# Layer norm of a transformer block: statistics in two halves, normalisation one iteration later

## Chip, cores and metric

The kernel runs on all 8 cores of one Trainium2 chip. Each core computes 1,024 tokens, with no exchange between cores. The metric is the device time of the slowest core, in microseconds (us).

## The reference, cut to what matters

```python
xn = layernorm(x)                        # 4 x 2048 tokens of 2048 features, fp32, no affine
q, k, v = xn @ Wq.T, xn @ Wk.T, xn @ Wv.T    # 16 query heads, 4 key/value heads of 128
q, k = rope(q), rope(k)
qf, kf = elu(q) + 1, elu(k) + 1
# causal linear attention: state += k v^T, z += k, out = (q state) / (q z + eps)
attn = out @ Wo.T
# mixture of 8 experts (top 2 of softmax(xn @ router_w.T)) plus a shared expert with a sigmoid gate
return x + attn + routed(xn) + sigmoid(xn @ shared_gate_w) * shared(xn)
```

## The kernel before

A core owns half of a sequence (the "main" tokens, 1,024). Its attention state begins with the sum over the first half, so every core also normalises and projects the first half of its sequence (the "prefix" tokens, 1,024) and multiplies the result by 0 or 1 (PMASK). Tokens are worked in 8 chunks of 128 (`TCH`). After the norms come the prefix keys and values, then main queries, keys and values, attention, the output projection, and 12 feed-forward units, which fill the time from about 1,100 us to the end.

The order on each engine is the order in which the Python program adds operations (`p.add`). Every engine executes its own list strictly in order. A wait is put in where an operation reads or overwrites what another engine or a DMA wrote; an operation that depends on an earlier one of its own engine gets a drain. A load is issued from the list of the engine named: prefix chunks from ScalarE (ACT), main chunks and small constants from SyncE (SP), weights from GpSimd (POOL).

The norm stage is the loop in lines 530 to 545. Names that matter:

- `xpre_dma(pc)` (L524) loads prefix chunk pc, 1 MB, into one of three slots of WA. The main chunks of x lie whole in OA, loaded by SP after the constants MASK, ID32, IDB, RMAT, ONESB and PMASK, which wait for each other because they all write the buffer `b_const`.
- `ln_stats` (L296) computes mean and 1/std of a chunk: a sum (DVE reduce, L300, for a main chunk; ACT pass, L304, for a prefix chunk), the sum of squares (ACT pass, L307), five tiny DVE operations (L312 to L321), and ln and exp on ACT (L326, L328). L307 writes the same small buffer as L300, so it waits for it.
- `ln_norm` (L332) subtracts and multiplies on DVE (L339), then transposes 16 blocks of 128x128 on TensorE (PE, L350) in four groups over two PSUM banks, emptied by DVE (L360) and ACT (L361). A main chunk is also kept in fp32 (L372 on DVE, L373 on ACT).
- `emit_main_norm` (L505) is `ln_norm` of a main chunk, then 32 fp32 PE instructions for the router logits (L513) and their copy by DVE (L520).

Iteration pc before: `ln_norm` of prefix chunk pc-1, the load of prefix chunk pc+2, `ln_stats` of prefix chunk pc, `ln_stats` of main chunk pc, `emit_main_norm` of main chunk pc-2. The first PE instruction after the loop is the prefix key projection (L439); its weights and the cos/sin tables are POOL loads that wait for WA slots and for the buffer TRASH, which the ACT passes write.

Of the kernel before, what the change touches and what calls it, by code (L numbers as in the profile page):

```python
# [12 lines left out]
B, S, DM = 4, 2048, 2048  # L13
H, KVH, HD = 16, 4, 128
NT = 1024
TCH = NT // 128
# [142 lines left out]
def build_program(debug=False):  # L159
# [45 lines left out]
    OA = nc.alloc_sbuf_tensor("OA", [128, TCH * DM], F32)  # L205
# [36 lines left out]
    b_oa = [Buf("oa%d" % i) for i in range(TCH)]  # L242
# [14 lines left out]
    b_stat = [Buf("stat%d" % i) for i in range(16)]  # L257
# [9 lines left out]
    def wa_bufs(c0, c1):  # L267
        return b_wa[c0 // 512: (c1 + 511) // 512]

    def u_bufs(byte0, byte1):  # L270
        return b_u[byte0 // 2048: (byte1 + 2047) // 2048]
# [4 lines left out]
    def dma(eng, dst_ap, src_ap, reads=(), writes=(), deps=(), tag=""):  # L276
        return p.add(eng, lambda e, d=dst_ap, s=src_ap: e.dma_start(d, s),  # L277
                     reads=reads, writes=writes, deps=deps, kind="dma", tag=tag)
# [14 lines left out]
    p.add("vector", lambda e, a=ones_ap: e.memset(a, 1.0), writes=[b_vt], tag="vtones")  # L293
    p.add("vector", lambda e: e.memset(STS32[:, :], 0.0), writes=b_sts32, tag="sts0")

    def ln_stats(uid, idx, src_ap, src_bufs, sum_eng="vector"):  # L296
        st = idx * 8
        sb = b_stat[idx]
        if sum_eng == "vector":
            p.add("vector", lambda e, s=src_ap, st=st: e.reduce_sum(  # L300
                STAT[:, st:st + 1], s, axis=AX.X),
                reads=src_bufs, writes=[sb], tag="lnsum%s" % uid)
        else:
            p.add("scalar", lambda e, s=src_ap, st=st: e.activation(  # L304
                TRASH[:, :], s, AF.Copy, accum_out=STAT[:, st:st + 1]),
                reads=src_bufs, writes=[sb, b_trash], tag="lnsum%s" % uid)
        p.add("scalar", lambda e, s=src_ap, st=st: e.activation(  # L307
            TRASH[:, :], s, AF.Square, accum_out=STAT[:, st + 1:st + 2]),
            reads=src_bufs, writes=[sb, b_trash], tag="lnsq%s" % uid)

        def stats(e, st=st):
            e.tensor_scalar(STAT[:, st + 2:st + 3], STAT[:, st:st + 1], 1.0 / DM, None, ALU.mult)  # L312
            e.tensor_scalar(STAT[:, st + 4:st + 5], STAT[:, st + 1:st + 2], 1.0 / DM, None, ALU.mult)
            e.drain()
            e.tensor_tensor(STAT[:, st + 3:st + 4], STAT[:, st + 2:st + 3],
                            STAT[:, st + 2:st + 3], ALU.mult)
            e.drain()
            e.tensor_tensor(STAT[:, st + 4:st + 5], STAT[:, st + 4:st + 5],
                            STAT[:, st + 3:st + 4], ALU.subtract)
            e.drain()  # L320
            return e.tensor_scalar(STAT[:, st + 4:st + 5], STAT[:, st + 4:st + 5],  # L321
                                   LN_EPS, None, ALU.add)
        p.add("vector", stats, reads=[sb], writes=[sb], tag="lnstat%s" % uid)

        def rstd(e, st=st):
            e.activation(STAT[:, st + 7:st + 8], STAT[:, st + 4:st + 5], AF.Ln)  # L326
            e.drain()
            return e.activation(STAT[:, st + 6:st + 7], STAT[:, st + 7:st + 8],  # L328
                                AF.Exp, scale=-0.5)
        p.add("scalar", rstd, reads=[sb], writes=[sb], tag="lnrstd%s" % uid)  # L330
# [171 lines left out]
    WA32 = WA.bitcast(F32)  # L502
    main_norms = []

    def emit_main_norm(ct):  # L505
        ln_norm("m_%d" % ct, 8 + ct, OA[:, ct * DM:(ct + 1) * DM], [b_oa[ct]], ct % 2,
                XN, [b_xn] * 16, keep32=True)
        oslot = 1 - ct % 2

        def rmm32(e, oslot=oslot):  # L510
            ins = None
            for ic in range(ICH):
                ins = e.matmul(PS[4][:, 0:NE],  # L513
                               U[:, oslot * 2048 + ic * 128: oslot * 2048 + (ic + 1) * 128],
                               RT32[:, ic * NE:(ic + 1) * NE], start=(ic == 0), stop=(ic == ICH - 1))
            return ins
        p.add("tensor", rmm32, reads=u_bufs(oslot * 8192, (oslot + 1) * 8192) + [b_rt],
              writes=[b_ps[4]], tag="rmm%d" % ct)

        p.add("vector", lambda e, ct=ct: e.tensor_copy(LG[:, ct * NE:(ct + 1) * NE],  # L520
                                                       PS[4][:, 0:NE]),
              reads=[b_ps[4]], writes=[b_lg], tag="lgstash%d" % ct)

    def xpre_dma(pc):  # L524
        xsl = pc % 3
        dma("scalar", WA32[:, xsl * 2048:(xsl + 1) * 2048], d_xp[pc * 128:(pc + 1) * 128, :],
            writes=wa_bufs(xsl * 4096, (xsl + 1) * 4096), tag="xpre%d" % pc)
    xpre_dma(0)
    xpre_dma(1)
    for pc in range(TCH + 2):  # L530
        if 1 <= pc <= TCH:
            qc = pc - 1
            xsl = qc % 3
            xs_ap = WA32[:, xsl * 2048:(xsl + 1) * 2048]
            ln_norm("p_%d" % qc, qc, xs_ap, wa_bufs(xsl * 4096, (xsl + 1) * 4096),
                    0, A1, b_a1, xs=xs_ap, xr_b=wa_bufs(xsl * 4096, (xsl + 1) * 4096))
        if pc + 2 < TCH:
            xpre_dma(pc + 2)
        if pc < TCH:
            xsl = pc % 3  # L540
            ln_stats("p_%d" % pc, pc, WA32[:, xsl * 2048:(xsl + 1) * 2048],
                     wa_bufs(xsl * 4096, (xsl + 1) * 4096), sum_eng="scalar")
            ln_stats("m_%d" % pc, 8 + pc, OA[:, pc * DM:(pc + 1) * DM], [b_oa[pc]])
        if pc >= 2:
            emit_main_norm(pc - 2)

    def g3(t, col):
        return bass.AP(t, col, [[t.shape[1], 128], [NE, TCH], [1, NE]])
# [40 lines left out]
    def drip_main_stats(oc):  # L589
        for ct in (2 * oc, 2 * oc + 1):  # L590
            if ct < TCH:
                ln_stats("m_%d" % ct, 8 + ct, OA[:, ct * DM:(ct + 1) * DM], [b_oa[ct]])
# [334 lines left out]
def _get_nc(debug=False):  # L927
    if debug not in _cached:
        _cached[debug] = build_program(debug)
    return _cached[debug]  # L930
# [79 lines left out]
```

## Time and profile before

| | |
|---|---|
| Time, median of 3 runs (lowest to highest) | 3640.73 us (3640.73 to 3801.4) |
| Profiled execution, its own time | 3640.74 us |
| Its span, slowest core (core 3) | 3638.9 us |
| Spans of the 8 cores | 3632.3 to 3638.9 us |
| PE busy | 3307.4 us, 91% of the span |
| DVE / ACT / POOL busy | 755.7 / 388.0 / 397.4 us |
| Last norm operation (router logits of main chunk 7 copied) | starts at 284.15 us |

The span runs from the first to the last instruction of one core; the time of the run is 1.8 us longer than the slowest span. In a timeline row the columns are: start in us, duration in us, engine, line, operation, what is written and what is read, shapes, count; in brackets the idle time of the engine just before it and what ended that. In a windows row they are: the stretch, its length, busy us and instruction count of PE, PEld (PE's weight load), DVE, ACT and POOL, the clock granted to TensorE as a share of 2.4 GHz, the busy share of the DMA engines, and GB/s.

### The profile page before, as it was taken

The page shows a single profiled execution, that of the slowest core. Times are in us where ns is not written, and L with a number is a line of the kernel's source. Part 1 is how long each engine was busy: PE and PEld are TensorE (multiplying, and loading weights), DVE is VectorE, ACT ScalarE, POOL GpSimd, SP SyncE. Part 2 cuts the span into 40 slices and gives each one's busy share as a digit, 9 for nine tenths or more (in the row PEclk, how much of TensorE's full clock was granted, in tenths as well). Part 3 has the DMA queues.
Part 4 walks back from the last instruction along what each step waited for, and adds up shares of the span by engine and source line. Part 5 has one row for each costly group of instructions (what it writes and reads, how often), then busy time and mean ns, then how long its engine had stood idle before and what let it go on. Part 6 is the DMA issues. An engine that isn't in the chain of part 4 may idle for free.

```text
span 3638.9 us, 39158 instructions; the slowest of 8 cores (3632.3 to 3638.9 us)
## 1 busy us (share of the span) xinstructions
PE 3307.4 (91%) x15536; PEld 1560.8 (43%) x15536; DVE 755.7 (21%) x1526; ACT 388.0 (11%) x709; POOL 397.4 (11%) x365
## 2 busy tenths in 40 slices
PE   2457886489999999999999999999999999999998
PEld 2343333344444444444444444444444444444443
DVE  2333444421021121211202112121020111201102
ACT  2321332310000000000000000000000000000000
POOL 0000110001111101011010110111101111011110
PEclk7558997589999999999999999999999999999999
DMA  4114563015877758567676666766668676686674
GB/s 153 35 18 52 47 58 48 1 30 56 78 99 87 69 79 81 67 81 69 86 77 72 79 66 91 71 77 79 62 88 77 72 83 60 87 81 66 83 67 124
DMA packets 678657, 259.68 MB, mean 71 GB/s; under 512 B 596688, under 2 KB 674896, under 8 KB 675408
## 3 DMA queue, kind: packets, MB, share of 16 engines
q0 software_dynamic: 674448, 231.83, 58.1%
q1 hardware_dynamic: 2880, 16.98, 1.4%
q10 hardware_dynamic: 1152, 8.39, 0.7%
q8 instruction: 127, 2.08, 0.2%
q14 instruction: 50, 0.41, 0.0%
HBM read 480.58 MB, written 8.39 MB: 134 GB/s over the span
## 4 chain that ended last, share of the span: by engine, by line
PE 89%; DVE 3%; ACT 3%; issue 2%; DMA 2%; DVEq 0%; ACTq 0%; SPq 0%; POOLq 0%
PE ps L818 25%; PE ps L870 25%; PE ps L832 25%; PE ps L439 3%; PE ps L718 3%; PE ps L466 2%; PE ps L513 2%; PE ps L350 1%; ACT TRASH L307 1%; PE ps L655 1%; DMA WA<-wqT 1%; DVE STAT L300 1%; PE pt L681 0%; PE ps L387 0%; PE ps L658 0%
## 5 line engine op out<-in xcount | busy, mean ns | idle before, releaser
L818 PE MATMUL ps<-XN,WA 128*128 128x512 bf16 x4224 | 957.1, 380 | 1.4 <-DMA WA<-wg 1.4
L832 PE MATMUL ps<-XN,WA 128*128 128x512 bf16 x4224 | 954.8, 379 | 0.0
L870 PE MATMUL ps<-U,A 128*128 128x512 bf16 x4224 | 913.6, 379 | 11.3 <-DVE A L847 11.3
L870 PEld LDWEIGHTS ps<-U,A 128*128 128x128 bf16 x4224 | 412.4, 98 | 512.5 <-issue 16.9
L818 PEld LDWEIGHTS ps<-XN,WA 128*128 128x128 bf16 x4224 | 413.8, 98 | 501.4 <-issue 4.7
L832 PEld LDWEIGHTS ps<-XN,WA 128*128 128x128 bf16 x4224 | 413.4, 98 | 498.3
L847 DVE TENSOR_TENSOR A<-GS,ps 128x512 bf16<-128x512 f32 x264 | 181.4, 687 | 1645.8 <-PE ps L832 1645.8
L843 ACT ACTIVATE GS<-ps 128x512 f32<-128x512 f32 x264 | 157.7, 597 | 2506.0 <-PE ps L818 2506.0
L888 DVE SCALAR_TENSOR_TENSOR OA<-ps,CMB,OA 128x512 f32<-128x512 f32 x256 | 180.4, 746 | 442.0 <-PE ps L870 442.0
L277 POOL DMA_DIRECT2D WA<-wg x88 | 100.5, 1142 | 853.2 <-PE ps L818 816.6
L439 PE MATMUL ps<-XN,WA 128*128 128x512 bf16 x640 | 147.3, 386 | 2.6 <-DMA WA<-wqT 2.4
L888 DVE SCALAR_TENSOR_TENSOR OA<-ps,SIG,OA 128x512 f32<-128x512 f32 x128 | 90.2, 746 | 221.0 <-PE ps L870 221.0
L277 POOL DMA_DIRECT2D WA<-wu x88 | 100.6, 1144 | 182.5 <-PE ps L832 182.5
L350 PE MATMUL ps<-ID,U 128*128 128x128 f32 x128 | 32.9, 425 | 88.3 <-DVE U L339 80.1
L439 PEld LDWEIGHTS ps<-XN,WA 128*128 128x128 bf16 x640 | 62.7, 99 | 80.3 <-issue 11.7
L277 POOL DMA_DIRECT2D WA<-swg x44 | 50.3, 1142 | 424.7 <-PE ps L818 424.7
L277 POOL DMA_DIRECT2D U<-wd x32 | 33.9, 1061 | 543.8 <-PE ps L870 527.3
L350 PE MATMUL ps<-ID,WA 128*128 128x128 f32 x128 | 30.8, 420 | 62.5 <-DVE WA L339 61.4
L655 PE MATMUL ps<-VT,AM 128*128 128x129 bf16 x128 | 35.3, 276 | 54.3 <-ACT A L671 34.0
L513 PE MATMUL ps<-RT,U 128*128 128x8 f32 x256 | 55.7, 361 | 13.8 <-DVE U L372 13.8
L350 PEld LDWEIGHTS ps<-ID,U 128*128 128x128 f32 x128 | 24.0, 220 | 96.8 <-issue 96.8
L513 PEld LDWEIGHTS ps<-RT,U 128*128 128x128 f32 x256 | 55.2, 332 | 16.8 <-issue 16.8
(115 smaller groups left out, 1201.5 us busy)
## 6 DMA issues: line engine op xcount, KB each, us to landing
WA<-wg POOLq DMA_DIRECT2D x88, 512.0 KB, 7.9
WA<-wu POOLq DMA_DIRECT2D x88, 512.0 KB, 7.5
U<-wd POOLq DMA_DIRECT2D x32, 1408.0 KB, 11.5
WA<-swg POOLq DMA_DIRECT2D x44, 512.0 KB, 9.1
WA<-swu POOLq DMA_DIRECT2D x44, 512.0 KB, 8.8
U<-swd POOLq DMA_DIRECT2D x16, 1408.0 KB, 11.5
WA<-x_prefix ACTq DMA_DIRECT2D x8, 1024.0 KB, 6.9
OA<-x_main SPq DMA_DIRECT2D x8, 1024.0 KB, 17.0
```

The source lines that it names most:

```text
L277: return p.add(eng, lambda e, d=dst_ap, s=src_ap: e.dma_start(d, s), reads=reads, writes=writes, deps=deps, kind="dma", tag=tag)
L350: ins = e.transpose(PS[bank][:, k * 128:(k + 1) * 128], x[:, ic * 128:(ic + 1) * 128], ID32[:, :])
L439: ins = e.matmul(PS[bank][:, :], WA[:, wbase + ic * 128: wbase + (ic + 1) * 128], srcT[:, ic * NT + tt * 512: ic * NT + tt * 512 + 512], s ...
L466: ins = e.matmul(PS[bank][:, :], srcT[:, ic * NT + ct * 128: ic * NT + ct * 128 + 128], WA[:, 4096 + ic * 512: 4096 + (ic + 1) * 512], sta ...
L513: ins = e.matmul(PS[4][:, 0:NE], U[:, oslot * 2048 + ic * 128: oslot * 2048 + (ic + 1) * 128], RT32[:, ic * NE:(ic + 1) * NE], start=(ic = ...
L718: ins = e.matmul(PS[pair[k]][:, :], A1[:, cc * NT + ct * 128: cc * NT + ct * 128 + 128], sl_t[:, cc * 512:(cc + 1) * 512], start=(cc == 0) ...
L818: ins = e.matmul(PS[bg][:, :], WA[:, gbase + ic * 128: gbase + (ic + 1) * 128], XN[:, ic * NT + tt * 512: ic * NT + tt * 512 + 512], start ...
L832: ins = e.matmul(PS[bu][:, :], WA[:, ubase + ic * 128: ubase + (ic + 1) * 128], XN[:, ic * NT + tt * 512: ic * NT + tt * 512 + 512], start ...
L843: p.add("scalar", lambda e, gsl=gsl, bg=bg: e.activation(GS[:, gsl * 512:(gsl + 1) * 512], PS[bg][:, :], AF.Silu), reads=[b_ps[bg]], write ...
L847: p.add("vector", lambda e, h2=hslice, gsl=gsl, bu=bu: e.tensor_tensor(h2, GS[:, gsl * 512:(gsl + 1) * 512], PS[bu][:, :], ALU.mult), read ...
L870: ins = e.matmul(PS[pair[kk]][:, :], A1[:, i * NT + ct * 128: i * NT + ct * 128 + 128], UB[:, dbase + i * 512: dbase + (i + 1) * 512], sta ...
L888: e.scalar_tensor_tensor(o, PS[pair[kk]][:, :], sap, o, ALU.mult, ALU.add),
```

## The change

`ln_stats` is cut in two. `ln_statsA` holds the two sums (L300 or L304, and L307). `ln_statsB` holds the five DVE operations and ln/exp. In iteration pc the order becomes: `ln_norm` of prefix chunk pc-2, `emit_main_norm` of main chunk pc-2, load of prefix chunk pc+1 (from pc = 1 on), `ln_statsA` of prefix and of main chunk pc, `ln_statsB` of prefix and of main chunk pc-1. No operation is added or removed; two prefix chunks instead of three are loaded ahead of the first statistics.

```diff
-    def ln_stats(uid, idx, src_ap, src_bufs, sum_eng="vector"):
+    def ln_statsA(uid, idx, src_ap, src_bufs, sum_eng="vector"):
...
         p.add("scalar", lambda e, s=src_ap, st=st: e.activation(
             TRASH[:, :], s, AF.Square, accum_out=STAT[:, st + 1:st + 2]),
             reads=src_bufs, writes=[sb, b_trash], tag="lnsq%s" % uid)
+
+    def ln_statsB(uid, idx):
+        st = idx * 8
+        sb = b_stat[idx]
 
         def stats(e, st=st):
...
     xpre_dma(0)
     xpre_dma(1)
     for pc in range(TCH + 2):
-        if 1 <= pc <= TCH:
-            qc = pc - 1
+        if pc >= 2:
+            qc = pc - 2
             xsl = qc % 3
             xs_ap = WA32[:, xsl * 2048:(xsl + 1) * 2048]
             ln_norm("p_%d" % qc, qc, xs_ap, wa_bufs(xsl * 4096, (xsl + 1) * 4096),
                     0, A1, b_a1, xs=xs_ap, xr_b=wa_bufs(xsl * 4096, (xsl + 1) * 4096))
-        if pc + 2 < TCH:
-            xpre_dma(pc + 2)
+            emit_main_norm(qc)
+        if 1 <= pc and pc + 1 < TCH:
+            xpre_dma(pc + 1)
         if pc < TCH:
             xsl = pc % 3
-            ln_stats("p_%d" % pc, pc, WA32[:, xsl * 2048:(xsl + 1) * 2048],
-                     wa_bufs(xsl * 4096, (xsl + 1) * 4096), sum_eng="scalar")
-            ln_stats("m_%d" % pc, 8 + pc, OA[:, pc * DM:(pc + 1) * DM], [b_oa[pc]])
-        if pc >= 2:
-            emit_main_norm(pc - 2)
+            ln_statsA("p_%d" % pc, pc, WA32[:, xsl * 2048:(xsl + 1) * 2048],
+                      wa_bufs(xsl * 4096, (xsl + 1) * 4096), sum_eng="scalar")
+            ln_statsA("m_%d" % pc, 8 + pc, OA[:, pc * DM:(pc + 1) * DM], [b_oa[pc]])
+        if 1 <= pc <= TCH:
+            ln_statsB("p_%d" % (pc - 1), pc - 1)
+            ln_statsB("m_%d" % (pc - 1), 8 + pc - 1)
```

## Rows read from the trace of the kernel before

**Rows 1.** Windows of the whole span: columns as explained above

```profile
72.00:280.00 208.00, 107.86 (x462) 93.94 (x463) 66.33 (x120) 58.30 (x94) 3.36 (x4) 0.52 0.11 23
1100.00:3639.00 2539.00, 2517.24 (x11655) 1139.42 (x11653) 417.51 (x599) 144.72 (x243) 317.29 (x281) 1.00 0.69 78
```

**Rows 2.** Timeline of one full iteration, from one prefix norm to the next

```profile
118.45 1.34 DVE L339 TENSOR_SCALAR WA<-WA,STAT 128x2048 f32<-128x2048 f32 x1
...
124.73 1.91 ACT L304 ACTIVATE TRASH<-WA 128x2048 bf16<-128x2048 f32 x1
...
126.81 1.91 ACT L307 ACTIVATE TRASH<-WA 128x2048 bf16<-128x2048 f32 x1
...
129.78 2.29 DVE L300 TENSOR_REDUCE STAT<-OA 128x1 f32<-128x2048 f32 x1
...
132.16 1.91 ACT L307 ACTIVATE TRASH<-OA 128x2048 bf16<-128x2048 f32 x1 [1.76 <-DVE STAT L300]
...
134.26 0.15 DVE L312 TENSOR_SCALAR STAT<-STAT 128x1 f32<-128x1 f32 x1 [2.20 <-ACT TRASH L307]
...
135.09 1.34 DVE L339 TENSOR_SCALAR U<-OA,STAT 128x2048 f32<-128x2048 f32 x1
135.27 0.20 ACT L326 ACTIVATE STAT<-STAT 128x1 f32<-128x1 f32 x1 [1.11 <-DVE STAT L321]
135.54 0.20 ACT L328 ACTIVATE STAT<-STAT 128x1 f32<-128x1 f32 x1
...
136.58 1.94 PE L350 MATMUL ps<-ID,U 128*128 128x128 f32 x8 [12.66 <-DVE U L339]
...
150.52 0.17 DVE L520 COPY LG<-ps 128x8 f32<-128x8 f32 x1 [7.22 <-PE ps L513]
150.63 1.35 DVE L339 TENSOR_SCALAR WA<-WA,STAT 128x2048 f32<-128x2048 f32 x1
```

**Rows 3.** Timeline of the last prefix norm and last two main norms, without statistics

```profile
247.44 1.34 DVE L339 TENSOR_SCALAR WA<-WA,STAT 128x2048 f32<-128x2048 f32 x1
...
252.76 1.34 DVE L339 TENSOR_SCALAR U<-OA,STAT 128x2048 f32<-128x2048 f32 x1
...
261.11 6.96 PE L513 MATMUL ps<-RT,U 128*128 128x8 f32 x32 [1.72 <-DVE U L372]
268.18 0.17 DVE L520 COPY LG<-ps 128x8 f32<-128x8 f32 x1 [7.22 <-PE ps L513]
...
283.89 15.86 PE L439 MATMUL ps<-A,WA 128*128 128x512 bf16 x64
284.15 0.17 DVE L520 COPY LG<-ps 128x8 f32<-128x8 f32 x1 [7.22 <-PE ps L513]
```

**Rows 4.** Chain that ended last, first 37 us: start us, us, what

```profile
7.00 8.30 DMA ID<-id
...
24.38 7.15 DMA OA<-x_main
31.62 2.30 DVE STAT L300
34.00 2.01 ACT TRASH L307 x2
```

**Rows 5.** DMA issues: written and read, count, size, us to landing; last row whole span

```profile
WA<-x_prefix ACTq DMA_DIRECT2D x1, 1024.0 KB, 4.9
...
RT<-rtT SPq DMA_DIRECT2D x1, 64.0 KB, 3.5
...
WA<-wkT POOLq DMA_DIRECT2D x8, 512.0 KB, 8.0
```

**Rows 6.** Windows near the start, of a full iteration, and of the last norms

```profile
7.50:10.00 2.50, 0.00 (x0) 0.00 (x0) 0.00 (x0) 0.55 (x1) 0.00 (x0) 1.00 0.98 331
37.50:40.00 2.50, 1.53 (x8) 1.56 (x8) 1.16 (x2) 0.09 (x1) 0.00 (x0) 1.00 1.02 328
...
118.00:150.00 32.00, 14.79 (x65) 12.85 (x65) 10.46 (x20) 10.14 (x16) 0.00 (x0) 0.55 0.10 33
...
262.00:280.00 18.00, 13.11 (x59) 11.93 (x60) 4.28 (x6) 2.15 (x4) 0.00 (x0) 0.50 0.00 1
```

**Rows 7.** Timeline: ACT's table load, first transposes, and loads that POOL issues

```profile
9.45 1.28 ACT L304 ACT_TABLE_LOAD   x1 [9.45 <-DMA WA<-x_prefix]
...
38.47 3.81 PE L350 MATMUL ps<-ID,WA 128*128 128x128 f32 x16 [38.47 <-DVE WA L339]
...
231.52 0.53 POOL L277 DMA_DIRECT2D TRASH<-cosTp  x1 [203.08 <-ACT TRASH L307]
...
236.08 2.31 POOL L277 DMA_DIRECT2D WA<-wkT  x2
```

## Prediction: 3640.7 us becomes what?

> **What bounds the kernel now.** I began with the windows over the whole span, to see in which stretch TensorE (PE) is not the bound. From 1,100 us on PE is busy 2517 of 2539 us; in the norm stage, which holds all of the change, it is busy 108 of 208 us [rows 1]. So everything turns on the time at which the norm stage ends: the first projection matmul follows at 283.89 us, just before the last copy of router logits at 284.15 [rows 3].
>
> Next, the timeline of one iteration. From one prefix norm to the next it lasts 150.63 - 118.45 = 32.18 us [rows 2]. The reader is to see one thread of work, handed from engine to engine: prefix norm and transposes, two ACT passes, the reduce on DVE, a third ACT pass, the tiny DVE operations, the main norm. PE meanwhile idles 12.66 us before the main transposes, although the statistics that they need were ready two iterations ago: DVE, in order, stands in the statistics of chunk pc before it comes to the main norm of chunk pc-2.
>
> The timeline at the end of the stage gives what the same two norms take with no statistics between: from prefix norm at 247.44 to logits copy at 268.18, 20.74 us [rows 3]. This is a template of the new iteration. Last, the chain of the first 37 us: the small load of ID takes 8.30 us, the first main chunk is asked for at 24.38 and lands at 31.6, and the first main statistics follow [rows 4].
>
> **The change, part by part.** Nothing is added or removed; only order counts.
>
> *A full iteration (pc = 2 to 7, six of them).* The two norms of chunk pc-2 come first: 20.74 us to the logits copy [rows 3]. Under the router matmuls ACT is free after its last eviction, so the two passes over the prefix chunk, 2.08 us apart (124.73 to 126.81 [rows 2]), cost nothing. They would cost 4.2 us were that cover gone. What isn't covered is queued behind the logits copy on DVE: the reduce of main chunk pc starts 0.11 us after it (the distance of the next DVE operation at 150.52 and 150.63), ACT's pass over the main chunk starts 2.38 us after the reduce (129.78 to 132.16), and ends for its reader 2.10 us later (134.26) [rows 2]. `ln_statsB` of the prefix chunk pc-1 has its DVE part behind the reduce. Both blocks, 0.83 us each (134.26 to 135.09), fit beside ACT's 2.10 us pass and are free. ACT's ln and exp stand behind that pass and are not: 0.27 + 0.20 us (135.27 to 135.54, and its duration) and 0.10 us for the hand-over to DVE (as from the accumulator read of the pass to L312). Then the next prefix norm may start. The main chunk's ln/exp comes after, and is wanted only 5.3 us later (252.76 - 247.44 [rows 3]): free. The iteration: 20.74 + 0.11 + 2.38 + 2.10 + 0.57 = 25.90 us, for 32.18 now, so 6.3 us less. Its unknown is the seam between logits copy and next norm, 5.2 us; I hold 0.5 us either way possible, which is 3 us over six.
>
> *The start.* The first prefix norm now waits for the statistics of two chunks of each kind. With the main chunk landing as now, the reduce starts at 31.62 and ACT's pass at 34.00 [rows 4]; three more passes at 2.08 us (sum and squares of prefix 1, squares of main 1) end with 2.10 + 0.57: 34.00 + 3 x 2.08 + 2.67 = 42.91 us. The load of prefix chunk 2 is now issued behind the pass of main chunk 0 and no longer ahead of everything. ID lands 8.30 us after its issue [rows 4], where a load of the same size on free DMA engines takes 3.5 [rows 5]; it lies beside three prefix loads. One megabyte at the 331 GB/s of that stretch [rows 6] is 3.2 us, and all loads up to the first main chunk hang on ID one after another. The relief lies between 0 and 8.30 - 3.5 = 4.8 us; I take 3.2, since ID lands right as prefix traffic ends. First prefix norm: 42.91 - 3.2 = 39.7 us.
>
> The Trainium skill, DMA: Bandwidth & Descriptors, section "Queues, rings and completion order", says that each DMA engine takes turns packet by packet between the queues that have work. By that rule SP's small ID load would not wait out ACT's third prefix load, the relief would be near 0 and the time 3.2 us longer. The 8.30 us speak against it [rows 4].
>
> *The loads.* A prefix chunk is now asked for one iteration before its use instead of two. It lands in 4.9 us [rows 5] and has about 25.9 us: free. Chunk 2, asked for at about 33 us amid the main loads, is wanted at about 39.7 + 13 = 53 us, and may be 6 us later than that before the reduce is overtaken.
>
> *The end.* Iteration pc = 8 has no sums: 20.74 + 0.11 us, then both small DVE blocks, 1.66 us, under which ln/exp of prefix 7 fit: 22.5 us. The last iteration is 20.74 us to the logits copy. Together: 39.7 + 6 x 25.9 + 22.5 + 20.74 = 238.3 us, where it is 284.15 now [rows 3]: 45.8 us less.
>
> *Behind the stage.* POOL's cos table waits for the last ACT pass on TRASH (231.52) and the first weights are issued at 236.08 [rows 7]. In the new order that last pass starts at 39.7 + 5 x 25.9 + 23.2 = 192.4 and ends at 194.5, so weights are asked for near 201 (transposes of prefix 6 done) and land 8.0 us after [rows 5], near 210, well before 238. Everything later keeps its order and moves as a block.
>
> **Sum.** Against the profiled execution, 3640.74 us (span 3638.9): 3640.7 - 45.8 = 3594.9 us. The median of the runs shown is 3640.73, the same. That is 1.3% faster, inside the 2% that about marks what a measurement of this kernel can tell from no change.
>
> **Rivals.**
> *Clock.* PE does the norms at half clock, 1.2 GHz. With its 12.66 us hole gone, it may be granted 2.4 GHz. The transposes would gain next to nothing: eight took 1.94 us at half clock [rows 2], and the first sixteen 3.81 us [rows 7] in a window at full clock [rows 6], against 2 x 1.94 = 3.88. The eight router groups of 6.96 us could halve at most: 8 x 3.5 = 28 us, giving 3567 us, 2.0% faster. Against it: from 262 to 280 us PE is busy 13.1 of 18 us with no statistics between, denser than the new iteration (the same 14.8 us of work as now, in 25.9), and the clock stays at 0.50 [rows 6]. The Trainium skill, TensorE: Matmul & The Clock Gate, section "HAM oscillation — how this bites in real kernels", advises to restructure a loop so that PE never idles long and stays at full clock; by that rule this change would bring the 28 us. The trace does not bear it out at such density.
>
> *Tables.* ACT loaded a function table once, 1.28 us [rows 7], and alternates copy, square, ln and exp without another. If the new order made it reload for ln and again for copy in each of eight chunks, and each lay in the seam, it would cost 8 x 2 x 1.28 = 20.5 us: 3615 us. Against it: the old order alternates the same functions as often.
>
> *Slower.* The prefix load, asked for late, holds up ACT's passes and so ln/exp and the next norm. Place: L304. It costs nothing up to some 32 us from issue to landing (25.9 + 6); from there each further microsecond is paid by five chunks (3 to 7). The gain is gone at 32 + 45.8/5 = 41 us, and at 60 us the time would be 3594.9 + 5 x 28 = 3735, 2.6% slower. The rows show 4.9 us outside the initial burst, so this is remote.
>
> *Swallowed.* The projection is not ready: were its weights still to land at 236.08 + 8.0 = 244 us [rows 5, 7], 6 us of the gain would go: 3601. Against it: their releaser moves by 37 us.
>
> **Chances.** Forecast 0.88; clock 0.04; tables 0.02; slower 0.02; swallowed 0.04. The forecast's own range adds the start (-1.6, +3.2), the seams (3 either way) and the clock's switching in later stages, of the size of the spread between cores' spans, 6.6 us: 3584 to 3606. With the swallowed case and part of the others I give 3583 to 3610. Faster by over 2% 0.04, within 2% 0.94, slower 0.02.
>
> **What would show it.** In the changed profile: PE's idle before the main transposes falls from 12.66 to some 1.3 us, and its idle before the prefix transposes rises from 1.7 to about 6.8 us (the 5.2 us seam and the 1.5 us of the prefix norm); prefix norms 25.9 us apart; ACT's L326 of the prefix chunk right behind the L307 pass on OA; ID landing near 12 us after the start instead of 15; the last logits copy near 238 us; the granted clock at 0.5 until then; later stages the same length. A period of 30 us or more, or a last copy near 238 with a span that did not follow, would prove me wrong: the first in the seam, the second in taking the rest as a block.

## The result, and the profile after

| | before | after |
|---|---|---|
| Lowest time | 3640.32 us | 3593.68 us |
| Profiled execution, its own time | 3640.74 us | 3593.68 us |
| Ratio to before (95% interval) | 1 | 0.988 (0.9859 to 0.9901) |
| Spans of the 8 cores | 3632.3 to 3638.9 us | 3582.9 to 3592.1 us |
| First prefix norm starts (L339 / L343), mean of 8 cores | 36.0 us | 38.6 us |
| Last logits copy starts (L520 / L524), mean of 8 cores | 283.1 us | 234.7 us |
| From that copy to the end of the span, mean of 8 cores | 3352.9 us | 3353.5 us |

The medians over all ten executions are 3705.11 us before and 3740.72 us after, because five of the ten of either kernel took 3766 to 4229 us (in those of after the late cores had a mean granted clock of 0.787 to 0.885), and the ratio is taken over the others. By the ratio the changed kernel is 1.2% faster; the interval leaves out 1, and the change is within the 2% that the prediction set as "no change". The predicted 3594.9 us stands beside 3593.68 us, the lowest and profiled execution; the median of all ten, 3740.72 us, lies outside the predicted range of 3583 to 3610 us.

In the page of after, PE's share has grown by one point because the span has shrunk; its busy time is the same.

```profile
span 3592.1 us, 39155 instructions; the slowest of 8 cores (3582.9 to 3592.1 us)
## 1 busy us (share of the span) xinstructions
PE 3306.7 (92%) x15536; PEld 1559.7 (43%) x15536; DVE 755.1 (21%) x1526; ACT 386.5 (11%) x709; POOL 398.3 (11%) x365
```

The windows of after (columns as in the section on the profile before) answer to [rows 1]. From 72 us to about the end of the norms it is 166 us, where the same window was 208 us before. The long stretch behind, from 1,054 us on, is unchanged: PE is busy 2517 of 2538 us, where it was 2517 of 2539.

```profile
72.00:238.00 166.00, 99.92 (x437) 86.53 (x438) 63.97 (x130) 55.86 (x94) 4.41 (x4) 0.53 0.16 35
...
1054.00:3592.00 2538.00, 2517.07 (x11654) 1139.33 (x11652) 417.55 (x599) 144.74 (x243) 317.25 (x281) 1.00 0.68 78
```

The timeline of one full iteration of after, on core 7, answers to [rows 2] and [rows 3]:

```profile
90.82 1.35 DVE L343 TENSOR_SCALAR WA<-WA,STAT 128x2048 f32<-128x2048 f32 x1 [0.92 <-ACT STAT L332]
...
92.31 3.97 PE L354 MATMUL ps<-ID,WA 128*128 128x128 f32 x16 [6.55 <-DVE WA L343]
...
96.15 1.34 DVE L343 TENSOR_SCALAR U<-OA,STAT 128x2048 f32<-128x2048 f32 x1
...
97.63 1.94 PE L354 MATMUL ps<-ID,U 128*128 128x128 f32 x8 [1.34 <-DVE U L343]
...
103.62 1.91 ACT L304 ACTIVATE TRASH<-WA 128x2048 bf16<-128x2048 f32 x1
...
104.50 6.97 PE L517 MATMUL ps<-RT,U 128*128 128x8 f32 x32 [1.73 <-DVE U L376]
...
111.57 0.17 DVE L524 COPY LG<-ps 128x8 f32<-128x8 f32 x1 [7.22 <-PE ps L517]
111.67 2.29 DVE L300 TENSOR_REDUCE STAT<-OA 128x1 f32<-128x2048 f32 x1
...
114.05 1.91 ACT L307 ACTIVATE TRASH<-OA 128x2048 bf16<-128x2048 f32 x1 [6.34 <-DVE STAT L300]
...
115.96 0.19 ACT L330 ACTIVATE STAT<-STAT 128x1 f32<-128x1 f32 x1
116.21 0.20 ACT L332 ACTIVATE STAT<-STAT 128x1 f32<-128x1 f32 x1
...
116.52 1.35 DVE L343 TENSOR_SCALAR WA<-WA,STAT 128x2048 f32<-128x2048 f32 x1 [0.92 <-ACT STAT L332]
```

The hole of 12.66 us ahead of the main transposes is 1.34 us. What is left of it stands as 6.55 us ahead of the prefix transposes: reduce, ACT's pass, ln and exp, norm, one after another behind the logits copy. Before, PE idled 1.70 us there:

```profile
119.94 3.97 PE L350 MATMUL ps<-ID,WA 128*128 128x128 f32 x16 [1.70 <-DVE WA L339]
```

So the two waits were 14.36 us together (12.66 and 1.70) and are 7.89 us now (1.34 and 6.55); the difference is the 6.48 us by which the iteration went from 32.18 to 25.70 us. From norm to copy it is 20.75 us, and the seam from copy to next norm is 4.95 us. The prefix passes (103.62) run under the router matmuls, as forecast.

### The profile page after: what moved, and what is told of

Read it like the earlier page. It is cut to its first block, busy times and chain, and to the rows that moved or that the text cites. A ratio compares the mean times of both kernels' runs of the same rounds, so it can differ in the third digit from the quotient of the medians.

```text
span 3592.1 us, 39155 instructions; the slowest of 8 cores (3582.9 to 3592.1 us)
## 1 busy us (share of the span) xinstructions
PE 3306.7 (92%) x15536; PEld 1559.7 (43%) x15536; DVE 755.1 (21%) x1526; ACT 386.5 (11%) x709; POOL 398.3 (11%) x365
## 3 DMA queue, kind: packets, MB, share of 16 engines
q8 instruction: 127, 2.08, 0.2%
## 4 chain that ended last, share of the span: by engine, by line
PE 90%; DVE 3%; ACT 2%; issue 2%; DMA 2%; ACTq 1%; DVEq 0%; SPq 0%; POOLq 0%
PE ps L824 25%; PE ps L876 25%; PE ps L838 25%; PE ps L443 4%; PE ps L724 3%; PE ps L470 2%; PE ps L517 2%; PE ps L354 1%; PE ps L661 1%; DVE STAT L300 0%; PE ps L391 0%; PE pt L687 0%; DMA WA<-wqT 0%; PE ps L664 0%; ACT A L677 0%
## 5 line engine op out<-in xcount | busy, mean ns | idle before, releaser
L354 PEld LDWEIGHTS ps<-ID,WA 128*128 128x128 f32 x128 | 24.9, 221 | 88.4 <-issue 88.3
L277 POOL DMA_DIRECT2D WA<-swu x44 | 50.3, 1143 | 92.5 <-PE ps L838 92.5
```

Source lines behind the costliest of these rows:

```text
L354: ins = e.transpose(PS[bank][:, k * 128:(k + 1) * 128], x[:, ic * 128:(ic + 1) * 128], ID32[:, :])
```

## The experiments

Each run is read by two numbers, as means over the 8 cores: start of the first prefix norm, and start of the last logits copy. Their difference is the norm stage proper.

| kernel | first norm | last copy | stage | copy to end | lowest time |
|---|---|---|---|---|---|
| before | 36.0 | 283.1 | 247.1 | 3352.9 | 3640.32 |
| after | 38.6 | 234.7 | 196.1 | 3353.5 | 3593.68 |
| e1, statistics whole | 41.0 | 239.5 | 198.4 | 3354.2 | 3598.99 |
| e10, one move only | 36.9 | 253.0 | 216.1 | 3352.6 | 3610.05 |
| e3, three loads | 41.7 | 237.8 | 196.2 | 3357.5 | 3611.87 |
| e9, before with two loads | 33.6 | 280.7 | 247.1 | 3354.4 | 3640.58 |
| e4, main squares twice | 43.3 | 251.4 | 208.2 | 3352.8 | 3609.19 |
| e5, prefix squares twice | 41.5 | 238.1 | 196.6 | 3353.7 | 3597.26 |
| e6, sums under the router | 39.3 | 204.6 | 165.3 | 3355.3 | 3564.53 |
| e7, no seam | 37.4 | 184.6 | 147.2 | 3355.2 | 3542.93 |
| e8, filler | 39.5 | 229.4 | 189.9 | 3358.4 | 3593.33 |

The column "copy to end" says that the program behind the norms moved as a block: it stays within 2.7 us in all but e3 and e8, while the last copy moves by up to 98.5 us. In e3 two cores needed 18 us more than the other six behind the copy; without those two it is 3352.9 us, and the time of 3611.87 us is theirs. In e8 all cores are longer, by 4.9 us in the mean. The times of e1, e3, e4, e5, e6 and e8 are one execution each, so the reading goes by the starts in the traces.

**Is it the order or the cut?** Theory: the gain is that statistics stand behind both norms and no longer between them. Rival: it comes from finishing them one iteration late.

```diff
--- after
             ln_statsA("m_%d" % pc, 8 + pc, OA[:, pc * DM:(pc + 1) * DM], [b_oa[pc]])
-        if 1 <= pc <= TCH:
-            ln_statsB("p_%d" % (pc - 1), pc - 1)
-            ln_statsB("m_%d" % (pc - 1), 8 + pc - 1)
+            ln_statsB("p_%d" % pc, pc)
+            ln_statsB("m_%d" % pc, 8 + pc)
```

> The changed kernel, but with the finishing half of the statistics (ln_statsB) of chunk pc directly behind its sums (ln_statsA) in the same iteration, so that only the order of the norms against the statistics is changed and nothing is split. Theory 'order' (the gain is that the statistics of the next chunk stand behind both norms and no longer between them): the seam on DVE grows only by the small DVE block of the main chunk, which now waits for ACT's pass: 0.11 + 2.38 + 2.10 + 0.83 = 5.4 us instead of 4.95, so prefix norms 26.2 us apart instead of 25.7, and iteration pc = 8, without statistics, shrinks by 1.7 us; the last logits copy of core 7 within 3 us of 236.4. Rival 'split' (the gain comes from finishing the statistics one iteration late, so that nobody waits for an ACT pass): the waits come back, prefix norms about 32 us apart, last copy near 275 us or later.

Measured: prefix norms 25.8 to 26.6 us apart on core 7 (20.9 in iteration pc = 8, which has no statistics), last copy there at 238.18 us; over the cores 239.5 against 234.7. Of the 48.4 us by which the last copy moved from before to after, the cut is worth 4.8, half of it at the start (41.0 against 38.6 us), where ACT's passes over chunk 1 now stand behind ln and exp of main chunk 0, and the first norm behind the small block of main chunk 1. The timeline shows the small change of seam: DVE waits for the pass once more (1.38 us), and no more.

```profile
117.13 0.15 DVE L316 TENSOR_SCALAR STAT<-STAT 128x1 f32<-128x1 f32 x1 [1.38 <-ACT TRASH L307]
...
118.00 1.35 DVE L343 TENSOR_SCALAR WA<-WA,STAT 128x2048 f32<-128x2048 f32 x1
```

The other way round, from before, with the one move:

```diff
--- before
+        if pc >= 2:
+            emit_main_norm(pc - 2)
         if pc + 2 < TCH:
             xpre_dma(pc + 2)
...
-        if pc >= 2:
-            emit_main_norm(pc - 2)
```

> The kernel before with one edit: emit_main_norm(pc-2) moved up, directly behind the prefix norm of chunk pc-1; statistics whole, three prefix chunks loaded ahead as before. Theory 'order': the iteration becomes 20.74 us for both norms plus a seam of 0.11 + 0.83 (small block of the prefix chunk) + 2.38 + 2.10 + 0.83 + handover = 6.3 us, 27.0 us in all; prefix norm 1 at 53.5 us as before, prefix norm 7 at 53.5 + 6 x 27.0 = 215.5, last logits copy at 215.5 + 20.85 + 15.43 = 251.8 us where before has 284.15: 32 us of the 47 us come from this one move. Rival 'split': no more than a few us are gained, last copy above 275 us.

The last copy came at 249.9 to 254.1 us, on core 3 at 250.46. Behind that copy four cores of this run needed 3387 to 3391 us and the other four 3352 to 3355, so its time, 3646.64 us, says nothing of the move, and the same kernel was timed once more:

> The same kernel as in the run of the one move alone (main norm directly behind the prefix norm, nothing else), here timed against the kernel before. Last logits copy at 250 to 252 us was seen; if the rest of the program follows as a block, the time is 3640.7 - 33 = 3608 us, ratio 0.991; if part of the 33 us is given back later, the ratio is above 0.994.

Measured: 3610.97 us (the median of four executions; 3608 forecast), ratio 0.9915 (0.9898 to 0.9933); the iteration of core 7 is 134.98 - 107.91 = 27.07 us, for a forecast of 27.0.

```profile
107.91 1.34 DVE L339 TENSOR_SCALAR WA<-WA,STAT 128x2048 f32<-128x2048 f32 x1
109.40 3.97 PE L350 MATMUL ps<-ID,WA 128*128 128x128 f32 x16 [7.92 <-DVE WA L339]
...
114.72 1.94 PE L350 MATMUL ps<-ID,U 128*128 128x128 f32 x8 [1.34 <-DVE U L339]
...
134.98 1.35 DVE L339 TENSOR_SCALAR WA<-WA,STAT 128x2048 f32<-128x2048 f32 x1
```

So of 48.4 us, 30.1 (283.1 - 253.0) are this one move; the stage proper shrank by 31.0 (247.1 - 216.1). Between this kernel and e1 lie 13.5 us (253.0 - 239.5): there the prefix norm is one chunk later too, so that prefix and main norm of the same chunk go together and no prefix norm at the beginning or main norm at the end goes alone, and the loads differ. No run parts the two directly. The loads alone are priced below at 2.4 to 3.1 us, so by difference some 10 to 11 us are left for the shift by one chunk; this is an estimate, not a run.

**The third load.**

```diff
--- after
     xpre_dma(1)
+    xpre_dma(2)
     for pc in range(TCH + 2):
...
-        if 1 <= pc and pc + 1 < TCH:
+        if 2 <= pc and pc + 1 < TCH:
```

> The changed kernel with prefix chunk 2 loaded ahead of the first statistics again, as before the change (three loads ahead, not two). Theory 'the third load holds up ID': ID lands at about 15.3 us instead of 12.1, the first main chunk is asked for at about 24.4 instead of 21.3, and the first prefix norm and everything behind it is 3.1 us later: last logits copy of core 7 at about 239.5 us. Rival 'the DMA engines take turns between the queues, so a small load does not wait out a large one of another queue, and the earlier start has another cause': ID lands near 12 us and the last copy stays near 236.4.

On core 7 ID lands 8.44 us after its issue instead of 5.35, and the last copy is at 239.53, as forecast; the stage keeps its length (196.2 against 196.1 us). The rival, by which ID lands near 12 us and the copy stays at 236.4, is out. The chain that ended last, start and length in us, first of e3:

```profile
7.12 8.44 DMA ID<-id
...
16.19 2.12 DMA IDB<-idb
```

and of after:

```profile
6.76 5.35 DMA ID<-id
...
12.75 2.19 DMA IDB<-idb
...
21.26 7.26 DMA OA<-x_main
```

From before, with the load of chunk pc+2 behind the statistics:

```diff
--- before
-        if pc + 2 < TCH:
-            xpre_dma(pc + 2)
         if pc < TCH:
...
             ln_stats("m_%d" % pc, 8 + pc, OA[:, pc * DM:(pc + 1) * DM], [b_oa[pc]])
+        if pc + 2 < TCH:
+            xpre_dma(pc + 2)
```

> The kernel before with one edit: the load of prefix chunk pc+2 is issued behind the statistics of chunk pc instead of ahead of them, so that two loads and not three go out at the start. Theory 'the third load holds up ID': IDB is asked for near 12.7 us instead of 15.6 to 15.9, the first main chunk near 21.2 instead of 24, the first prefix norm near 33 us instead of 35 to 37, and the rest follows with unchanged 32.2 us iterations: last logits copy near 280 us, 3 us earlier; this is the part of the gain that has nothing to do with the order of norms and statistics. Rival: the later prefix loads now come too late and the 3 us are lost again.

The first norm is 2.4 us earlier in the mean (33.6 against 36.0), and the stage keeps its 247.1 us. The time didn't follow: the slowest core's span is 3639.0 us, as before. The mean span did drop, 3636.1 to 3635.2, by less than the 2.4 us of the copy; the part behind the copy lasts 3350.6 to 3356.8 us from core to core in these two runs, a spread larger than the relief. So the relief is shown where it arises, in both directions, and is too small to show in the time of a program this long.

**Which work lies on the seam.** The pass over a chunk made twice, once for main and once for prefix chunks; the repetition computes the same sums again.

```diff
--- after, in ln_statsA
-        p.add("scalar", lambda e, s=src_ap, st=st: e.activation(
-            TRASH[:, :], s, AF.Square, accum_out=STAT[:, st + 1:st + 2]),
+        for rep in range(2 if sum_eng == "vector" else 1):     # e5: 1 and 2 exchanged
+            p.add("scalar", lambda e, s=src_ap, st=st: e.activation(
+                TRASH[:, :], s, AF.Square, accum_out=STAT[:, st + 1:st + 2]),
...
```

> The changed kernel with ACT's pass over each main chunk (L307, 2.08 us) made twice; the repetition writes the same values. Theory 'this pass lies on the seam between logits copy and next prefix norm': each of the six full iterations grows by 2.08 us (25.7 to 27.8), the start by two passes (chunks 0 and 1), 4.2 us: last logits copy at 236.4 + 12.5 + 4.2 = 253.1 us, and the span grows by the same 16.7 us. Rival 'the passes are hidden and something else (a load, TensorE) sets the iteration': under 4 us in all.

> The changed kernel with ACT's pass for the squares of each prefix chunk (L307, 2.08 us) made twice; the repetition writes the same values. Theory 'the prefix passes lie under the router matmuls': the six full iterations stay 25.2 to 25.7 us and only the start grows, by one pass: last logits copy of core 7 at 236.4 + 2.1 = 238.5 us. Rival 'it is ACT's total work that sets the iteration': the same 15 us or so as the doubled main pass cost.

On core 7 the last copy came at 251.87 us in e4 (253.1 forecast) and at 237.73 in e5 (238.5 forecast). The same instruction, 2.08 us from one to the next, costs 12.1 us of stage for the main chunks (208.2 - 196.1, so 2.0 per full iteration) and 0.5 us for the prefix chunks. Part of the price is hidden by the clock: in e4 the first eight main transposes of core 7 took 1.07 us in all six full iterations, in after in two of six (1.94 us in the others). Four of these iterations of e4 take 27.33 us, where after's with 1.07 us take 25.24 to 25.26: 2.1 us, the whole pass (the other two take 27.63 and 27.64). The wait that absorbs it is to be seen in e5: ACT idles 4.26 us before the main pass, where in after it idled 6.34.

```profile
107.05 1.91 ACT L308 ACTIVATE TRASH<-WA 128x2048 bf16<-128x2048 f32 x1
...
109.13 1.91 ACT L308 ACTIVATE TRASH<-WA 128x2048 bf16<-128x2048 f32 x1
...
115.39 1.91 ACT L308 ACTIVATE TRASH<-OA 128x2048 bf16<-128x2048 f32 x1 [4.26 <-DVE STAT L300]
```

**Taking the seam away.** If the seam is all that separates 25.7 us from the 20.85 us of two norms (20.74 from norm to logits copy, and 0.11 to the next DVE operation), the logits copy has to go behind the statistics.

```diff
--- after (emit_logits_copy is the last p.add of emit_main_norm, on its own)
             ln_statsB("m_%d" % (pc - 1), 8 + pc - 1)
+        if pc >= 2:
+            emit_logits_copy(pc - 2)
```

> The changed kernel with one operation moved: the copy of the router logits (waiting for the router matmuls, 7.2 us) is placed behind the statistics of the iteration, no longer ahead of them, so that reduce, ACT pass, small operations and ln/exp run while TensorE does the router matmuls. Theory 'what is left of the iteration over 20.85 us is the seam': prefix norms 20.85 us apart instead of 25.7 in all iterations, 22.6 us in the one before last also 20.85; last logits copy of core 7 at 39.9 + 7 x 20.85 + 20.74 = 206.6 us, time 29.8 us less, 3564 us. Rival 'DVE or ACT is too full for that': ACT's evictions and passes push the norms, iteration above 23 us.

Measured: 3564.53 us (one execution), prefix norms 20.9 and later 20.5 us apart; last copy of core 7 at 206.46, for a forecast of 206.6. TensorE's longest idle time in an iteration of core 7 is now 1.78 us, before the prefix transposes:

```profile
124.13 0.17 DVE L525 COPY LG<-ps 128x8 f32<-128x8 f32 x1 [3.03 <-PE ps L517]
124.30 1.35 DVE L343 TENSOR_SCALAR WA<-WA,STAT 128x2048 f32<-128x2048 f32 x1
...
125.80 3.97 PE L354 MATMUL ps<-ID,WA 128*128 128x128 f32 x16 [1.78 <-DVE WA L343]
```

One step further, the normalisation itself goes ahead of the wait (`part` cuts `ln_norm` into its DVE operation and the rest):

```diff
--- e6
+            if qc >= 1:
+                emit_logits_copy(qc - 1)
+            main_part(qc, "norm")
+            prefix_part(qc, "rest")
+            main_part(qc, "rest")
+            emit_router(qc)
...
+            sumsA_p(pc)
+        if 1 <= pc <= TCH:
+            ln_statsB("p_%d" % (pc - 1), pc - 1)
+            ln_statsB("m_%d" % (pc - 1), 8 + pc - 1)
+        if pc < TCH:
+            sumsA_m(pc)
+        if 1 <= pc <= TCH:
+            prefix_part(pc - 1, "norm")
+    emit_logits_copy(TCH - 1)
```

> As the kernel with the logits copy behind the statistics, and further: the finishing half for chunk pc-1 ahead of the sums of the main chunk pc, the prefix norm on DVE of the next chunk and then the logits copy and the main norm on DVE ahead of the transposes' evictions, so that TensorE finds both normalised chunks ready when the router matmuls end. Theory: iteration of 7.0 us router, some 4.4 us prefix transposes and 6.9 us main transposes, 18.3 us; first prefix transposes at 39.2 us, last logits copy at about 186 us, 50 us before the changed kernel's; time about 3543 us, ratio to before 0.973. Rival 'the two PSUM banks and their evictions set the norms': main norm first on DVE delays the eviction of the prefix transposes by what it wins, iteration 19.5 to 20.9 us, time 3553 to 3564 us.

Measured: ratio 0.973 (0.9715 to 0.9746), lowest time 3542.93 us: the quickest kernel of the study, 50 us below after, as forecast (about 3543 us). Logits copies are 18.2 to 18.4 us apart on core 7, the last at 183.44 (about 186 forecast). In the timeline the prefix transposes need no releaser any more, and the main norm runs beside them:

```profile
91.60 1.95 PE L357 MATMUL ps<-ID,WA 128*128 128x128 f32 x8
91.86 0.17 DVE L536 COPY LG<-ps 128x8 f32<-128x8 f32 x1 [2.04 <-PE ps L528]
92.19 1.35 DVE L344 TENSOR_SCALAR U<-OA,STAT 128x2048 f32<-128x2048 f32 x1 [0.16 <-issue]
...
96.31 1.94 PE L357 MATMUL ps<-ID,U 128*128 128x128 f32 x8
...
103.18 6.97 PE L528 MATMUL ps<-RT,U 128*128 128x8 f32 x32 [1.73 <-DVE U L379]
```

**The clock.** The prediction had a rival by which full clock would be worth up to 28 us. To see what it is worth, TensorE's idle time was filled; the filler's results go nowhere.

```diff
--- after, in emit_main_norm behind the router matmuls
+        def filler(e):
+            ins = None
+            for _ in range(60):
+                ins = e.matmul(PS[5][:, 0:128], IDB[:, :], IDB[:, :], start=True, stop=True)
+            return ins
+        p.add("tensor", filler, reads=[b_const], writes=[b_ps[5]], tag="fill%d" % ct)
```

> The changed kernel with 60 more bf16 matmuls of 128x128 on constants behind each router group, into a PSUM bank that nothing reads; at half clock (0.107 us each, from 0.427 us for 512 columns) they are 6.4 us and fill TensorE's 6.55 us of idle time between router group and next prefix transposes. They compute nothing that is used. Theory 'transposes and router matmuls run at half clock because TensorE idles in every iteration, and would gain from the full one': the granted clock rises to 1.00 in the norm stage, eight transposes take 1.07 us instead of 1.94 us and a router group 3.5 us instead of 6.97: iterations shorter by about 0.5 us for the transposes and 3.5 us for the router group, last copy near 236 - 8 x 4 = 204 us. Rival 'fp32 router matmuls are bound by their weight loads and not by the clock': clock up, router group still 6.9 us, at most 0.5 to 1 us per iteration won. Rival 'the filler doesn't lift the clock': last copy at 236.4 to 239 us, clock 0.5.

The answer is in two views of core 7, windows and timeline. The granted clock came back to 1.00 at the end of the filler, and there eight transposes took 1.07 us instead of 1.94. It had fallen to 0.50 again before the next router group began, among the main transposes, where TensorE idles 1.76, 1.29 and 1.72 us between its groups (the transposes at 117.56 took 1.06 us for eight, those at 119.91 took 1.08 us for four, which in e7 take 0.63 at full clock). It then stayed at 0.50 through the group, although TensorE was busy without a gap (6.82 of 6.82 us), and through most of the filler.

```profile
99.64:106.46 6.82, 6.82 (x32) 6.82 (x33) 0.00 (x0) 3.13 (x4) 0.00 (x0) 0.50 0.34 137
106.46:113.00 6.54, 6.31 (x61) 6.13 (x61) 4.91 (x13) 2.59 (x6) 0.00 (x0) 0.55 0.00 0
113.10:119.00 5.90, 3.19 (x24) 2.57 (x24) 3.33 (x4) 1.17 (x2) 0.00 (x0) 1.00 0.00 0
```

```profile
99.64 6.97 PE L517 MATMUL ps<-RT,U 128*128 128x8 f32 x32 [1.73 <-DVE U L376]
106.46 6.31 PE L527 MATMUL ps<-IDB 128*128 128x128 bf16 x60
...
113.16 1.07 PE L354 MATMUL ps<-ID,WA 128*128 128x128 f32 x8 [0.39 <-DVE WA L343]
...
117.56 1.06 PE L354 MATMUL ps<-ID,U 128*128 128x128 f32 x8 [1.76 <-DVE U L343]
119.91 1.08 PE L354 MATMUL ps<-ID,U 128*128 128x128 f32 x4 [1.29 <-ACT U L377]
...
123.97 6.97 PE L517 MATMUL ps<-RT,U 128*128 128x8 f32 x32 [1.72 <-DVE U L376]
```

The stage shrank by 6.2 us (196.1 to 189.9), about 1.2 us for each of the later iterations. The time, 3593.33 us in one execution, stayed where it was: the part behind the copy was 4.9 us longer. Whether the filler causes that was not followed up.

In no run did a whole router group have full clock, but the trace of e7 holds one that began with it. On core 5 the granted clock was 1.00 for the first 0.38 us of the group at 47.89 us, then 0.50:

```profile
47.89 6.62 PE L528 MATMUL ps<-RT,U 128*128 128x8 f32 x32 [2.00 <-DVE U L379]
...
47.89:48.27 0.38, 0.38 (x4) 0.38 (x4) 0.25 (x2) 0.38 (x1) 0.00 (x0) 1.00 1.14 345
48.27:54.51 6.24, 6.24 (x31) 6.24 (x32) 4.40 (x9) 5.67 (x10) 0.00 (x0) 0.50 0.93 314
```

The group took 6.62 us and not 6.97: in 0.38 us at full clock TensorE did what takes 0.73 us at half. An estimate from this one case is that these matmuls take about half as long at full clock too, so that the prediction's 28 us was a fair price for a clock that was never granted.

The Trainium skill, TensorE: Matmul & The Clock Gate, section "HAM oscillation — how this bites in real kernels", advises not to let the PE idle. For the prefix transposes and the first eight main ones the trace agrees: with the hole behind the router group filled they ran at 2.4 GHz. For this stage as a whole it doesn't: e6 and e7 have no hole above about 2 us, and their norms ran mostly at half clock (e7, core 7, 60 to 110 us: 0.53; e6 by its durations, sixteen prefix transposes in 3.97 us). Whether the clock goes down there for the holes of 0.9 to 2 us that are left between the groups of transposes, or for what TensorE executes, no run parts: none fills these holes.

## Why the prediction was right or wrong, point by point

- **What failed: the range.** The mechanism and the gain came out as forecast, 47.1 us (3640.74 to 3593.68) for 45.8. The stated range of 3583 to 3610 us does not hold the median of all ten executions, 3740.72 us. The step that failed is the term for "the clock's switching in later stages", which was put at 6.6 us, the spread between the spans of the cores in one execution. It takes 3640.73 us, the median of three, as the level of every execution, although the highest of the three was 3801.4. From one execution to another the same kernel moved by 635 us (3593.68 to 4228.31 us), with the mean granted clock of its cores between 0.787 and 0.957. What lowers the clock in them no run shows; the kernel before has such executions too, up to 4225.48 us. The terms of the range as given also add up to 3607.7 us at the upper end (3594.9 + 3.2 + 3 + 6.6), not 3606; that decides nothing.
- **The full iteration.** Forecast 25.90 us, measured 25.70 or 25.24 (core 7: norms at 39.88, 65.58, 90.82, 116.52). The template of 20.74 us held to 0.01. The seam was 4.95 for 5.16: ACT's ln starts 1.91 us behind the start of the pass (114.05 to 115.96), while I had taken the 2.10 us after which another engine reads its result. This ln belongs to the chunk before and does not read the result of that pass.
- **The shorter iterations.** 25.24 instead of 25.70 comes from the clock. In those the first eight main transposes fall into a stretch at full clock, 1.07 us instead of 1.94, and 0.46 us arrive at the end: DVE's first eviction starts 0.74 us behind the first transpose instead of 1.19, and from there to the router group it is 5.68 us in both. I had left this out, on a wrong reading (below). On core 7 two of the six full iterations have it, 0.9 us together; the last iteration has it too, but its second DVE eviction of the prefix transposes came 0.35 us later than in the others, so only 0.1 us is left (20.65 us for 20.74).
- **The start.** Forecast 39.7 us, measured 39.88 on core 7 and 38.6 in the mean; relief by the missing load forecast 3.2, measured 3.1 both on after (41.7 against 38.6) and in ID's landing (8.44 against 5.35), 2.4 from before. The case weighed in the prediction, in which the queues take turns and the relief is near 0, did not come about: with one megabyte more on ACT's queue the 64 KB load of SP's landed 3.1 us later, about the 3.2 us that a megabyte takes at 331 GB/s. What the DMA engines do packet by packet no run here shows.
- **The end.** Last copy forecast at 238.3, measured at 236.40 on core 7. The move of before's slowest core to after's, 284.15 to 236.40, is 47.75 us, for a forecast of 45.8. Of the 2 us between them, 6 x 0.2 = 1.2 are the seams and 1.0 is the clock; 0.2 to 0.3 were given back at the start (39.88 for 39.7) and in iteration pc = 8 (22.57 for 22.5).
- **As a block.** Confirmed by the column "copy to end", within its spread. One detail took a bit back: the key projection met full clock later, so its first 64 matmuls took 16.69 us and not 15.86.
- **The clock rival** was rightly given a small chance (the full clock did not come), but with a wrong reading. The step that failed there is "the transposes would gain next to nothing". It compared 3.81 us for the first sixteen, in a window that shows clock 1.00 [rows 6, 7], with 2 x 1.94. The same contradiction is in after, where the windows up to the first recorded fall, near 74 us, all show 1.00: sixteen transposes at 67.07 us need the time of half clock, and eight at 72.38 that of full clock. Only behind that fall do clock and durations go together:

```profile
67.07 3.97 PE L354 MATMUL ps<-ID,WA 128*128 128x128 f32 x16 [6.55 <-DVE WA L343]
...
72.38 1.07 PE L354 MATMUL ps<-ID,U 128*128 128x128 f32 x8 [1.35 <-DVE U L343]
...
67.00:71.00 4.00, 3.84 (x16) 3.11 (x16) 1.40 (x3) 0.59 (x1) 0.00 (x0) 1.00 0.00 0
118.00:122.00 4.00, 3.88 (x16) 3.11 (x16) 1.45 (x3) 0.59 (x1) 0.00 (x0) 0.50 0.00 0
123.30:124.40 1.10, 1.07 (x8) 0.86 (x8) 0.33 (x1) 0.00 (x0) 0.00 (x0) 1.00 0.05 15
```

  Sixteen transposes fill 3.84 us of one window and 3.88 of the other, at 1.00 and at 0.50 by the record; eight at a 1.00 that can be believed need 1.07. The sign "the granted clock at 0.5 until then" was therefore wrong as well: short stretches at full clock came in after too, as at 123.30. The other half of that rival, 28 us from router groups, did not come: not even with the filler was the clock up for them. Nor was the condition of the rival met by this change: by the prediction's own sum PE would still idle 6.8 us in every iteration (6.55 measured). Only e6, e7 and e8 took that idle time away.
- **Tables, late loads, weights.** None came about: ACT still loads one table in the norm stage (at 9.51 us), the prefix chunks land in time, and the key weights are asked for at 199.26 us (forecast near 201), land within 9.4 us and are wanted at 236.

## What to carry to other kernels

On an engine that works its list in order, what matters is whose wait stands ahead of work that is ready. One call moved up seven lines was worth 30 us; cutting the statistics in two was worth 5. Look next for the copy that waits for the last matmul of a group, and put everything that is independent of it ahead: that gave another 50 us.

## What the runs showed of the hardware

- Up to its first recorded fall the granted clock reads 1.00 and says nothing: on core 7 of after 16 transposes at 67.07 us took 3.97 us, as at a recorded 0.50 (92.31), and 8 at 72.38 took 1.07 us. Durations decide.
- 32 fp32 matmuls of 128x8 keep TensorE busy for 6.97 us at a granted 0.50. Being busy for so long did not raise the clock: it had fallen before each of these groups on core 7 of e8, and stayed down. In the one group that began at 1.00 (e7, core 5) it fell after 0.38 us, and the group took 6.62 us.
- Eight fp32 transposes of 128x128: 1.94 us at 0.50, 1.07 us at 1.00. Of the 0.87 us, 0.46 reach the end of the iteration, as the evictions begin 0.45 us earlier and then take the same time.
- A 64 KB load beside three 1 MB loads of another queue landed after 8.4 us (e3), beside two after 5.4 us (after).
